# A decoder layer's attention helpers in another order on four engines

### Which function is being tuned?

```python
scores = jnp.einsum('bhqd,bhkd->bhqk', qh, kh) / jnp.sqrt(jnp.float32(HD))
attn = jax.nn.softmax(scores, axis=-1)
out = jnp.einsum('bhqk,bhkd->bhqd', attn, vh)
...
x = _layernorm(x + _L0_attn_ref(x, ...), axis=-1)
x = _layernorm(x + _L0_xattn_ref(x, ctx_1024, ctx_1024, ...), axis=-1)
x = _layernorm(x + _L0_ffn_ref(x, ...), axis=-1)
```

### Which lines change?

- The load of the second half of the cross-attention key weights (`load_next_keys(1)`) is issued behind the maxima rows of self-attention's second group instead of ahead of them.
- The scaling of group 1's output moves from GpSimd to VectorE, in both attentions (`POOL_SCALES`).
- The copy of a group's output out of PSUM comes behind the second exponential of the step instead of the fourth, except for the last group; the roundings come behind other exponentials (`ROUND_OUT`).
- GpSimd makes two of the four low parts of the residual behind the additions of group 3 instead of group 2, and TensorE adds these two residual tiles behind the last step instead of in steps 14 and 15.
- Two subtractions on VectorE for the feed-forward weights come one step later.

```diff
-POOL_SCALES = 2
+POOL_SCALES = 1
...
+ROUND_OUT = {(2 * KT, 1): 0, (2 * KT + 3, 1): 1, (3 * KT + 2, 3): 2}
...
             load_next_keys(0)
-            load_next_keys(1)
             stack_queries(SELF, 1, range(1, 2))
...
             max_rows(SELF, 1)
+            load_next_keys(1)
             stack_queries(SELF, 1, range(2, NC))
...
-                    if g == ALL_ADDED:
-                        scale_out(layer, g - 1)
-                        if g == ALL_ADDED:
-                            pool.wait_ge(o_scaled, q)
...
             def between_cross(g):
-                if g in (1, 2):
+                if g in (1, NGRP - 1):
 
-                    for t in (2 * g - 2, 2 * g - 1):
+                    for t in (g - 1, g):
                         pool.wait_ge(res_hi, t + 1)
...
-                        if g and kt == 0 and c == 3:
+                        if g and kt == 0 and c == (3 if g == NGRP - 1 else 1):
                             copy_out(layer, g - 1)
-                        if n == 2 * KT and c == 2:
-                            round_out(layer, 0)
-                        if n >= 2 * KT and kt == KT - 1 and c == 3:
-                            round_out(layer, g - 1)
+                        if (n, c) in ROUND_OUT:
+                            round_out(layer, ROUND_OUT[n, c])
...
             def between_cross(n):
-                if n == 13:
+                if n == 14:
                     dve.wait_ge(f_hi, 2)
...
-                        if group and layer == CROSS:
+                        if group and layer == CROSS and t < 2:
                             add_residual(t)
...
+                if layer == CROSS:
+                    add_residual(2)
+                    add_residual(3)
                 for t in range(2 if layer else QT):
                     out_products(layer, t, (NGRP - 2,))
```

### What does the profiler show before the change?

The page is one execution under the profiler, slowest core; times in us unless marked ns, Lnnn a source line. Parts: engine busy times, 40 slices in busy tenths (PEclk is TensorE's granted clock), DMA queues, the critical chain, the costliest instruction groups (busy, mean ns, idle before and its releaser), DMA issues.

```text
span 256.6 us, 3612 instructions; the slowest of 8 cores (252.0 to 256.6 us)
## 1 busy us (share of the span) xinstructions
PE 239.6 (93%) x1200; PEld 148.3 (58%) x1200; DVE 183.1 (71%) x265; ACT 144.9 (56%) x268; POOL 144.2 (56%) x156
## 2 busy tenths in 40 slices
PE   7889999995999999999998999999999987999991
PEld 7668877652344443437886887654444433558850
DVE  2579898967079798944986278967788897367854
ACT  3566636463477668642784352486775773725623
POOL 2199898486068990900185046049588864508254
PEclk9999999998599999999999999999999997999997
DMA  6997799679000050069438279770000000000004
GB/s 162 303 343 239 180 266 248 147 164 261 5 0 5 0 166 0 3 167 308 170 95 197 60 175 209 188 182 20 3 5 1 3 3 0 0 3 3 0 0 164
DMA packets 12266, 28.50 MB, mean 111 GB/s; under 512 B 4437, under 2 KB 4695, under 8 KB 11480
## 3 DMA queue, kind: packets, MB, share of 16 engines
q1 hardware_dynamic: 12248, 28.28, 41.4%
HBM read 14.44 MB, written 1.05 MB: 60 GB/s over the span
## 4 chain that ended last, share of the span: by engine, by line
PE 63%; DMA 8%; POOL 7%; DVE 7%; SPq 6%; issue 5%; ACT 3%; POOLq 0%; ACTq 0%; DVEq 0%
PE g L1299 12%; PE g L1477 11%; PE x L1355 9%; PE o_acc L1381 9%; PE g L1335 7%; PE s_acc L1397 5%; PE x L1436 4%; DMA raw<-c_wv 4%; POOL acc L534 3%; DMA prob<-xT 2%; DMA q_stack<-neg_rows 2%; SPq L355 2%; POOL w_lo L621 2%; PE x L1594 2%; SPq L338 1%
## 5 line engine op out<-in xcount | busy, mean ns | idle before, releaser
L991 DVE TENSOR_REDUCE neg_max<-x 128x2 f32<-128x1024 f32 x64 | 75.5, 1214 | 22.3 <-PE x L1355 22.2
L773 ACT ACTIVATE prob<-g 128x512 f32<-128x512 f32 x112 | 60.9, 596 | 31.7 <-PE g L1477 31.3
L1477 PE MATMUL g<-q_stack,k_stack 98*128 98x512 f32 x128 | 48.8, 450 | 4.4 <-DMA q_stack<-neg_rows 3.1
L1477 PEld LDWEIGHTS g<-q_stack,k_stack 98*128 98x128 f32 x128 | 22.1, 193 | 41.1 <-ACT prob L773 23.6
L1355 PE MATMUL x<-k_stack,q_stack 96*128 96x512 f32 x128 | 38.5, 402 | 0.0
L534 POOL TENSOR_TENSOR acc<-res,prob 128x512 f32<-128x512 f32 x16 | 21.5, 1368 | 21.7 <-PE s_acc L1397 17.7
L534 POOL TENSOR_TENSOR acc<-prob 128x512 f32<-128x512 f32 x16 | 21.5, 1369 | 21.4 <-ACT prob L773 11.6
L1381 PE MATMUL o_acc<-prob,values 128*32 128x512 f32 x224 | 30.7, 620 | 0.2
L1355 PEld LDWEIGHTS x<-k_stack,q_stack 96*128 96x128 f32 x128 | 23.6, 191 | 6.6 <-DVE neg_max L991 1.5
L1299 PE MATMUL g<-x_hi,w_hi 128*128 128x512 f32 x48 | 19.1, 397 | 1.9 <-DVE x_lo L1150 1.0
L1299 PE MATMUL g<-x_lo,w_hi 128*128 128x512 f32 x48 | 18.7, 390 | 0.0
(11 more groups left out here) (193 smaller groups left out, 454.8 us busy)
## 6 DMA issues: line engine op xcount, KB each, us to landing
k_stack<-prob SPq DMA_DIRECT2D x42, 128.0 KB, 2.4
q_stack<-o_hi SPq DMA_DIRECT2D x16, 128.0 KB, 3.4
q_stack<-acc SPq DMA_DIRECT2D x14, 128.0 KB, 2.3
prob<-xT SPq DMA_DIRECT2D x4, 256.0 KB, 5.4
prob<-a_wq SPq DMA_DIRECT2D x4, 256.0 KB, 9.1
acc<-rotary SPq DMA_DIRECT2D x2, 512.0 KB, 7.8
res<-rotary SPq DMA_DIRECT2D x2, 512.0 KB, 10.9
raw<-a_wv SPq DMA_DIRECT2D x1, 1024.0 KB, 8.6
```

Of the source, the lines that this page charges most:

```text
L773: act.activation(p_tile(layer, n)[:, c], G[i % NG][:, :], ACT.Exp, scale=SCALE).then_inc(g_evac, 1)
L991: dve.reduce_max(neg_max[:, a % 2, col:col + 2], X[n % NX][:, :].rearrange("p (t k) -> p t k", t=2), AX.X, negate=True).then_inc(x_done, 1)
L1477: pe.matmul(g_bank(("score", layer, n, c))[:, :], k_stack[0:98, slot, P * kt:P * kt + P], q_stack[0:98, slot, :], start=True, stop=True).t ...
```

### What were the times without the change?

| | before |
|---|---|
| time, median of 3 runs | 259.45 us (259.12 to 261.02) |
| profiled execution: span of core 4, the slowest | 256.6 us |
| spans of the other cores | 255.4, 256.0, 254.9, 252.0 (cores 0 to 3), 253.3, 255.9, 255.4 (5 to 7) |
| mean granted TensorE clock, cores 4, 6, 3 | 0.975, 0.983, 0.996 |
| busy on core 4: PE, DVE, ACT, POOL | 239.6, 183.1, 144.9, 144.2 us |
| self-attention's steps, cross-attention's steps | about 46 to 111 us, 163 to 227 us |
| core 6: PE's waits for the maxima rows' DMA | 1.0 us, one wait |
| core 6: PE's wait for the last addition of group 2, cross | 2.0 us |
| core 6: granted clock from 54 to 58 us, from 213 to 217 us | 0.50, 1.00 |

### What did the forecast say?

TensorE was taken to bound both attention stages; core 4 would win 8.8 us, but core 6 only 2.0 + 0.7 us, to 253.2 us. With 2.85 us between time and span: 256.0, lowered to 255.6 us for a shorter queue (252.5 to 258.3).

### What happened to the run time?

Run time went down by 1.4%.

| | before | changed |
|---|---|---|
| median, taken side by side | 260.24 us | 255.05 us (254.40 to 256.09, 4 runs) |
| ratio to the kernel before | 1 | 0.9862, 95% interval 0.9827 to 0.9896 |
| span of the slowest core | 256.6 us (core 4) | 253.8 us (core 2) |
| spans, lowest and mean of the cores | 252.0, 254.9 us | 247.7, 250.4 us |
| mean granted clock of the cores | 0.985 | 0.989 |

One disturbed run of the kernel before, of 279.46 us, is in its median but not in the ratio; without it the median is 259.45 us. The kernel is 1.4% faster (0.9862; the interval leaves 1.0 to 1.7%). The mean of the spans fell by 4.5 us, that of the slowest core by 2.8 us.

The account below looks back on a forecast made before the run.

Parts of the forecast that it names:

- The queue: Self-attention's second maxima rows: with half of c_wk loaded behind them, TensorE's 2.7 us DMA wait gives some 2.2 us back.
- a delay of the later queries' stacks: Self-attention: the c_wk half moved back delays these stacks, TensorE waits there instead; not faster, near 260.5 us.
- VectorE beside GpSimd: Cross-attention: without GpSimd's scaling and low parts beside them, VectorE's fourth additions end 2.3 us earlier, covering TensorE's 2.0 us wait.
- The scaling at 0.7 us on VectorE: Cross-attention: scaling group 1's output on VectorE instead of GpSimd takes 0.7 us, against 1.59 us on GpSimd.
- Earlier copies and roundings give perhaps 0.7 us: Group outputs copied out of PSUM and rounded earlier: perhaps 0.7 us, counted for core 4 and core 6.
- Which core is the slowest: Core 6 sets the time: it waits at the first group's rows, wins only 2.7 us, to 253.2 us; core 1 not much more.
- The clock: Low clock behind the two waits comes back: about 2.4 us after the maxima rows, up to 1.5 us in cross-attention.

### Why was the prediction right, and where a step of it was not?

The forecast was 255.6 us (252.5 to 258.3) for a measured 255.05 us. The main cause of the gain is two waits of TensorE: that for the DMA of maxima rows fell from 2.8 to 1.1 us in the mean of the cores (the later load, put into the kernel before alone, made it 1.2% faster), and that of 2.0 us for a sum of VectorE in cross-attention went on all cores. A third wait, for ScalarE, rose from 1.4 to 2.2 us and gave part of it back. The time came out close, but not every term behind it did.

**The queue: right.** The forecast said that self-attention's second maxima rows wait in the DMA queue behind 1 MB of the next weights, and that loading half of it behind them gives some 2.2 us back and the clock behind the wait as well. Measured: with this load moved alone the kernel before became 1.2% faster (258.31 against 261.3 us), and TensorE's mean wait for such rows in self-attention fell from 2.6 to 0.8 us; with it put back in the changed kernel, the ratio rose from 0.9862 to 0.9926 and the wait to 2.5 us. On the five cores that waited at the second rows (0, 2, 3, 4 and 7), these landed 4.2 to 4.9 us after their issue before, and on all cores 1.8 to 3.0 us after the change. The Trainium skill's page "DMA: Bandwidth & Descriptors", section "Queues, rings and completion order", says that on each DMA engine descriptors are consumed in ring order. By that rule small rows issued last wait for what was issued ahead of them, and the traces agree. The gain is not certain for a core: with the late rounding described below, one core still waited 2.8 us for rows that landed after 4.3 us. The way in which the forecast could have failed, a delay of the later queries' stacks, did not occur: the trace shows no wait of TensorE behind the first rows of self-attention on any core but for maxima rows and ScalarE.

**VectorE beside GpSimd: right as a mechanism.** The forecast said that GpSimd's scaling of group 1's output and two low parts of the residual, which it makes at the same time, stretch VectorE's four additions to 5.75 us, and that TensorE's wait of 2.0 us for their sum goes with them. It went on all cores, and the additions took 2.49 us. The end of the next four additions was forecast 2.3 us earlier; its own terms give 2.6 us (5.75 - 2.48 - 0.7), and the stretch became 2.7 us shorter (8.8 to 6.1 us). Two things were not seen. First, either piece alone could have gone: with only the scaling back the additions took 3.55 us, with only the low parts back 3.57 us, and TensorE waited for that sum in neither; with both back they took 5.74 us and it waited 2.0 us. So moving the low parts changed nothing measurable (ratio 0.9868 without it, 0.9862 with it). What the 2.0 us wait is worth as time is less sure than that it went: when it came back with the low parts, the ratio rose from 0.9840 to 0.9896, with intervals that overlap. Second, the stretched operations are those that read two tensors in SBUF: VectorE's maxima, with one source in PSUM, took 1.21 us beside GpSimd's additions as elsewhere. The Trainium skill's page "SBUF — State Buffer", section "Who interferes with whom", says so: a VectorE instruction with two SBUF inputs contends with a GpSimd instruction that reads SBUF. The traces agree, with the sizes above: over 4.9 us of GpSimd's work the four additions lost 3.3 us.

**The scaling at 0.7 us on VectorE: half wrong.** The forecast priced the scaling, once on VectorE, at 0.7 us. It took 0.69 us in cross-attention, but 1.72 us in self-attention, since there GpSimd's additions still ran for the first 1.2 us of it. The forecast had applied the contention to what the change takes away from GpSimd and not to what it brings to VectorE.

**"Earlier copies and roundings give perhaps 0.7 us": wrong.** This is the failed step. The forecast added 0.7 us for copying group outputs out of PSUM, and rounding them, earlier. The rounding of group 1 was moved ahead of two exponentials of its step, and it waits for the scaling: ScalarE stood for 1.7 to 2.0 us in self-attention and 0.94 us in cross-attention, and TensorE behind it for 1.4 to 1.7 us and 0.5 to 0.6 us, on all eight cores. With this one rounding put back behind the fourth exponential, those waits were 0.3 us or nothing and the kernel took 252.69 us, 0.9741 of the kernel before instead of 0.9862. The change as it stands leaves this 1.2% lying. The other earlier copies and roundings gave nothing: with them and the later load, but with GpSimd's work and the rounding of group 1 where they stood, the ratio was 0.9896, and with the later load alone 0.9884.

**Where moving the scaling paid.** With the late rounding and the low parts where the change puts them, putting the scaling back on GpSimd cost 1.0% (252.69 to 255.13 us; the intervals, 0.9692 to 0.9790 and 0.9793 to 0.9886, do not overlap). The visible wait lies all in self-attention, not at the sum in cross-attention: GpSimd gets to the scaling behind four additions, and TensorE waits 0.8 to 2.0 us at the next step. The forecast had not counted this.

**Which core is the slowest: the number near, the reason misread.** The forecast added up 8.8 us for core 4 and 2.7 us, to 253.2 us, for core 6, and let core 6 set the time, as one of those that wait at the first maxima rows. It took the 1.0 us that core 6 waited for a rows' DMA for that wait. The trace of the kernel before puts this 1.0 us in cross-attention; at the first rows core 6 waited 2.0 us, under "issue":

```profile
51.28 0.70 PE L1477 MATMUL g<-q_stack,k_stack 98*128 98x512 f32 x2 [2.03 <-issue]
176.88 0.73 PE L1477 MATMUL g<-q_stack,k_stack 98*128 98x512 f32 x2 [0.99 <-DMA q_stack<-neg_rows]
```

The forecast also gave core 1 (256.0 us) not much more than core 6, though core 1's clock had fallen to 0.57 behind the 2.0 us wait in cross-attention, as core 4's had. Core 4 went from 256.6 to 253.3 us, core 6 from 255.9 to 249.5 us and core 1 from 256.0 to 250.4 us. The cores that wait at the first rows change from one execution to the next: cores 1, 5 and 6 in the kernel before (1.8 to 2.0 us), cores 2 and 4 in the changed one, for 2.2 and 2.5 us, and these were the slowest at 253.8 and 253.3 us. So that a core of this kind sets the end was right, and which core it is was chance. That the time came within 0.6 us is luck in part, as errors cancelled: too much credit for copies and roundings, too little for the queue and the scaling.

**The clock.** The granted clock was 0.54 for 6 us behind the 2.7 us wait and 0.59 for 4 us behind the 2.0 us wait on the slowest core before, and 1.00 in both places on it after. The 2.4 and 1.5 us of the forecast for them are most of what these stretches can hold (6 us at 0.54 and 4 us at 0.59 lose 2.8 and 1.6 us), and core 4 did not keep them: it now waited at the first rows, with a clock of 0.63 and 0.52 from 50 to 58 us. And behind the same 2.0 us wait it had stayed at 1.00 on six of eight cores, so this part of the sum is a chance for a core and not a sure term. The mean clock rose from 0.985 to 0.989 only, as the dips behind the first rows stayed (on cores 1, 5 and 6 before, on cores 1, 2 and 4 after).

What stays open: what the 2.0 us wait for the sum is worth as time, why some cores wait at the first maxima rows and others not, and whether that wait, shown only as time without a named releaser, could be shortened. No run tried that. Nor was any of the earlier copies or the later weight subtractions tried by itself; only together they were seen to give nothing.

### What carries over to other kernels?

Before an instruction is moved forward in an engine's order, look at when its input is ready: a helper that waits holds up everything behind it, here two exponentials and then TensorE, for 2.2 us in all. Work moved from GpSimd to VectorE frees VectorE's two-input additions only where GpSimd is then idle; price the moved piece itself beside what GpSimd still does. Small transfers that release the next stage go ahead of bulk loads in a queue, and a wait that two pieces of work make together may be taken away by moving either.

### What did the hardware show beyond this?

GpSimd's scaling of 1.59 us beside VectorE's additions cost them 1.06 us (2.49 to 3.55), and the pair of 1.59 and 3.32 us cost 3.26 us, so VectorE lost about two thirds of the time that GpSimd worked. The scaling itself is stretched too: beside VectorE's maxima, for group 0 in the kernel before, it takes 1.29 us. One after the other the four additions and the scaling would take 2.49 + 1.29 = 3.78 us, and together they took 3.55 us, so running these two side by side saved next to nothing. GpSimd's four additions take 5.13 us beside VectorE's maxima and 6.38 us beside VectorE's subtractions of two tensors in SBUF (in group 3 of self-attention, kernel before).

Waits of the same length left some cores at full clock and took others down for several microseconds: from 213 to 217 us, behind the 2.0 us wait of the kernel before, cores 1 and 4 showed a mean granted clock of 0.57 and 0.59 and the other six 1.00. So a low clock seen behind a wait on one core is a cost that may come, not one to count on. Where a stretch lay wholly within such a time the clock was 0.50, which is 1.2 of 2.4 GHz (core 6, 54 to 58 us).
